# Ternary feed-forward: three levels of a Hadamard transform by additions, products of 256 columns, and a ring of three blocks

**Trace summary.** One profiled execution on the slowest core, in us unless ns is written; L12 is line 12 of the kernel. 1 busy time (PEld: TensorE's weight loads), 2 busy tenths in 40 slices (PEclk: granted clock), 3 DMA queues, 4 the chain that ended last, 5 costly groups with the idle time before them and its releaser, 6 DMA issues. The chain is left out here.

```text
span 2345.9 us, 35426 instructions
## 1 busy us (share of the span) xinstructions
PE 2001.3 (85%) x12000; PEld 774.5 (33%) x12000; DVE 1525.2 (65%) x2422; ACT 1273.5 (54%) x1901; POOL 1346.2 (57%) x887
## 2 busy tenths in 40 slices
PE   3999999999999966999885989998996529999970
PEld 1222222222222222444431222232221525666640
DVE  5555555555555557676556777787773886777758
ACT  2576666687777554554421666666664414545520
POOL 2687878887888754666604222323221657888850
PEclk9999999999999988999995999999998559999995
DMA  3122222122222047000003133322330226777738
GB/s 104 33 65 74 69 69 65 43 69 75 63 69 60 20 125 199 1 1 1 1 1 78 42 57 65 64 60 51 56 61 12 79 83 195 219 230 220 231 125 347
DMA packets 165111, 204.25 MB, mean 87 GB/s; under 512 B 40908, under 2 KB 113100, under 8 KB 162776
## 3 DMA queue, kind: packets, MB, share of 16 engines
q1 hardware_dynamic: 143976, 163.33, 24.8%
q0 software_dynamic: 15360, 33.60, 4.5%
q10 hardware_dynamic: 5616, 5.32, 0.7%
HBM read 158.81 MB, written 59.85 MB: 93 GB/s over the span
## 5 line engine op out<-in xcount | busy, mean ns | idle before, releaser
L700 DVE TENSOR_REDUCE a_negmax<-a_ps_max 128x2 f32<-128x1024 f32 x256 | 312.1, 1219 | 213.4 <-PE a_ps_max L477 213.4
L1158 DVE TENSOR_REDUCE a_negmax<-a_ps_max 128x1 f32<-128x512 f32 x512 | 328.3, 680 | 104.2 <-PE a_ps_max L999 103.6
L1105 ACT ACTIVATE a_probs<-a_ps_st 128x512 f32<-128x512 f32 x512 | 276.4, 597 | 165.9 <-PE a_ps_st L1026 165.4
L618 ACT ACTIVATE a_probs<-a_ps_st 128x1024 f32<-128x1024 f32 x256 | 262.4, 1025 | 164.0 <-PE a_ps_st L497 164.0
L430 POOL TENSOR_TENSOR a_added_up<-a_added_up,a_probs 128x1024 f32<-128x1024 f32 x128 | 301.8, 2358 | 10.1 <-ACT a_probs L618 7.7
L508 PE MATMUL a_ps_o<-a_probs,a_values 128*64 128x512 f32 x1024 | 276.2, 618 | 0.0
L430 POOL TENSOR_TENSOR a_added_up<-a_probs 128x1024 f32<-128x1024 f32 x64 | 150.5, 2352 | 152.1 <-ACT a_probs L618 152.0
L999 PE MATMUL a_ps_max<-a_k_st,a_q_st 96*128 96x512 f16 x512 | 204.5, 400 | 31.3 <-issue 26.0
L1026 PE MATMUL a_ps_st<-a_q_st,a_k_st 97*128 97x512 f16 x512 | 198.4, 392 | 1.4 <-ACT a_probs L1105 1.3
L43 PE MATMUL s_gu<-s_xT,s_gu_h 128*128 128x384 f16 x768 | 189.0, 329 | 1.9 <-DVE s_xT L2324 1.9
L954 POOL TENSOR_TENSOR a_heads_out<-a_plain,a_inverse 128x512 f32<-128x512 f32 x32 | 40.8, 1275 | 251.1 <-DMA a_inverse<-a_dram_inverse 242.6
(11 more groups left out here) (456 smaller groups left out, 4371.0 us busy)
## 6 DMA issues: line engine op xcount, KB each, us to landing
s_raw<-in_guT SPq DMA_DIRECT2D x32, 768.0 KB, 4.9
m_y_tok<-f_nothing SPq DMA_DIRECT2D x16, 1024.0 KB, 10.1
c_yg<-m_y_tok SPq DMA_DIRECT2D x16, 1024.0 KB, 7.9
a_inverse<-a_dram_inverse SPq DMA_DIRECT2D x124, 128.0 KB, 3.0
a_ctx_in<-in_ctx SPq DMA_DIRECT2D x32, 256.0 KB, 3.0
a_w_raw<-in_wgT SPq DMA_DIRECT2D x32, 256.0 KB, 3.0
a_w_raw<-in_wuT SPq DMA_DIRECT2D x32, 256.0 KB, 3.0
a_w_raw<-in_wdT SPq DMA_DIRECT2D x32, 256.0 KB, 2.7
```

The lines of the kernel that those rows point to most:

```text
L618: act.activation(probs[:, s % RING, :, :], ps_st[:, :, :], ACT.Exp).then_inc(exped, 1)
L700: dve.tensor_reduce(negmax[:, v % 2, :, i % KD], ps_max[:, :, :], AX.X, ALU.max, negate=True).then_inc(maxed, 1)
L1105: act.activation(probs[:, s // HG % 3, s % HG, :], ps_st[:, s % BANKS, :], ACT.Exp, scale=DH1 ** -0.5).then_inc(exped, 1)
L1158: dve.tensor_reduce(negmax[:, g % 2, at:at + 1], ps_max[:, i % BANKS, :], AX.X, ALU.max, negate=True).then_inc(maxed, 1)
```

**Old kernel.**

| what | value |
|---|---|
| profiled execution, its own time / its span | 2348.01 us / 2345.9 us |
| granted TensorE clock, mean of the span | 0.931 |
| feed-forward, from the cast of `had` to the first memset of the next stage | 868.3 to 1232.2 us |
| TensorE, VectorE, ScalarE, GpSimd busy in 1040 to 1080 us | 39.52, 28.41, 21.02, 28.79 us of 40 |
| the same in 1160 to 1200 us | 29.73, 19.96, 14.07, 8.70 us of 40 |
| start of one transform product to the start of the next | 0.21 us |
| silu of a chunk; scaling of its gate; its write to `h` | 627; 684; 686 ns |

**Computes.**

```python
def act_quant(x):          # per token, 8 bits
    scale = 128. / clip(max(abs(x), -1), 1e-5)
    return clip(round(x * scale), -128, 127) / scale

def fwht(x):               # Walsh-Hadamard transform over the last dimension
    n = x.shape[-1]; h = 1
    while h < n:
        x = x.reshape(-1, n // (2 * h), 2, h)
        a, b = x[..., 0, :], x[..., 1, :]
        x = stack([a + b, a - b], -2).reshape(-1, n); h *= 2
    return x / sqrt(n)

gate = act_quant(x) @ ternary(w_gate).T        # 512 -> 2048
up   = act_quant(x) @ ternary(w_up).T          # 512 -> 2048
inter = silu(gate) * up
y = act_quant(fwht(inter)) @ ternary(w_down).T # 2048 -> 512
```

**Patch.** A third level is made by additions: the results of two quads (`h3`) are added on VectorE and subtracted on GpSimd (`last_level`), so the products with `had` have 256 columns in place of 512, and each output column is a sum of four products in place of eight. The halves `hh` and `hl` lie in a ring of three blocks of eight chunks in place of two blocks of sixteen. The transform of a tile begins 23 slots behind in place of 19. Quad 1 and the last quad go to VectorE beside 0, 2 and 3. Each tile's peaks are taken over 1024 columns twice in place of 512 four times. `xn`, `xq` and `gscale` have one buffer each; the first four tiles use `h3` and `h2` in their place.

```diff
-    LAG = 19
+    LAG = 23
-    VECTOR_BLOCKS = (0, 2, 3)
+    VECTOR_QUADS = (0, 1, 2, 3, CH // NB - 1)
+    PAIRS = CH // (2 * NB)
-        had = sb("had", [P, NA, NA * P], F16)
+        had = sb("had", [P, 2, 2 * P], F16)
-        hh, hl = sb("hh", [P, 2, NC_, G * P], F16), sb("hl", [P, 2, NC_, G * P], F16)
+        h3, hb = (sb(n, [P, 2, NB, G * P], F32) for n in ("h3", "hb"))
+        hh, hl = sb("hh", [P, 3, 2 * NB, G * P], F16), sb("hl", [P, 3, 2 * NB, G * P], F16)
-        HIGH_AT = {NB * A + (6 if A in VECTOR_BLOCKS else 7 if A == 1 else 5): A for A in range(CH // NB)}
+        SUM_AT = {{0: 10, 1: 18}.get(p, 8 * p + 11): p for p in range(PAIRS)}
...
             elif step == 2:
                 eng.wait_ge(paired, 2 * A + 2)
-                need(eng, low_done, A)
-                eng.tensor_tensor(hb[:, 0:2, :], h2[:, 0:2, :], h2[:, 2:4, :], ALU.add).then_inc(butterflied, 1)
+                need(eng, summed, A // 2)
+                need(eng, differed, A // 2)
+                eng.tensor_tensor(h3[:, A % 2, 0:2, :], h2[:, 0:2, :], h2[:, 2:4, :], ALU.add).then_inc(crossed, 1)
...
+        def last_level(eng, p, part, op, done):
+            eng.wait_ge(crossed, 4 * p + 4)
+            need(eng, low_done, 2 * (p - 1) + part + 1)
+            eng.tensor_tensor(hb[:, part, :, :], h3[:, 0, :, :], h3[:, 1, :, :], op).then_inc(done, 1)
...
         # GpSimd
-            for A in range(CH // NB):
-                if A not in VECTOR_BLOCKS:
-                    for step in range(4):
-                        butterflies(pool, A, step)
-                g, blk = A // NA, slice(NB * (A % NA), NB * (A % NA) + NB)
-                pool.wait_ge(high_done, A + 1)
-                pool.tensor_tensor(hl[:, g % 2, blk, :], hb[:, :, :], hh[:, g % 2, blk, :], ALU.subtract).then_inc(low_done, 1)
+            for p in range(PAIRS):
+                for A in (2 * p, 2 * p + 1):
+                    if A not in VECTOR_QUADS:
+                        for step in range(4):
+                            butterflies(pool, A, step)
+                last_level(pool, p, 1, ALU.subtract, differed)
+                for part in range(2):
+                    par, blk = chunks_of(p, part)
+                    pool.wait_ge(high_done, 2 * p + part + 1)
+                    pool.tensor_tensor(hl[:, par, blk, :], hb[:, part, :, :], hh[:, par, blk, :], ALU.subtract).then_inc(low_done, 1)
...
         # TensorE, transform
-                block_products(nc, ps_f[:, bb, :], [(x[:, g % 2, NB * a + bb, tokens(t)], had[:, a, :]) for a in range(NA) for x in (hh, hl)],
-                               True, True).then_inc(f_done, 1)
+                for part in range(2):
+                    last = block_products(nc, ps_f[:, bb, 2 * P * part:2 * P * part + 2 * P],
+                                          [(x[:, (2 * g + a) % 3, NB * part + bb, tokens(t)], had[:, a, :]) for a in range(2) for x in (hh, hl)], True, True)
+                last.then_inc(f_done, 1)
...
         # ScalarE: one slot after the sum, behind silu(n)
-                if n in HIGH_AT:
-                    high(HIGH_AT[n])
+                if n - 1 in SUM_AT:
+                    high(SUM_AT[n - 1], 0)
+                    high(SUM_AT[n - 1], 1)
+            def high(p, part):
+                par, blk = chunks_of(p, part)
+                act.wait_ge((summed, differed)[part], p + 1)
+                if p >= 3:
+                    act.wait_ge(f_done, NC_ * ((p - 3) // 2 + 1))
+                act.activation(hh[:, par, blk, :], hb[:, part, :, :], ACT.Copy).then_inc(high_done, 1)
...
         # VectorE, at the end of slot n, behind combine_up(n)
+                if n in SUM_AT:
+                    last_level(dve, SUM_AT[n], 0, ALU.add, summed)
```

More of the change, by code:

```diff
@@ L1230, in ternary_ffn @@
         wd = wq[:, 2, :].rearrange("p (k n) -> p k n", k=NC_)
-        had = sb("had", [P, NA, NA * P], F16)
+        had = sb("had", [P, 2, 2 * P], F16)
         ones = sb("ones", [P, P], F32)
-        xn = sb("xn", [P, 2, D], F32)
-        xq = sb("xq", [P, 2, D], BF16)
+        xn = sb("xn", [P, D], F32)
+        xq = sb("xq", [P, D], BF16)
         xqT = sb("xqT", [P, 2, KD, G * P], BF16)
@@ L1238, in ternary_ffn @@
         adiag = sb("adiag", [P, G, P], F32)
-        gscale = sb("gscale", [P, 2, G * P], F32)
+        gscale = sb("gscale", [P, G * P], F32)
         gate = sb("gate", [P, 2, G * P], F32)
-        h, h2, hb = (sb(n, [P, NB, G * P], F32) for n in ("h", "h2", "hb"))
-        hh, hl = sb("hh", [P, 2, NC_, G * P], F16), sb("hl", [P, 2, NC_, G * P], F16)
-        peak = sb("peak", [P, 2, NB], F32)
+        h, h2 = (sb(n, [P, NB, G * P], F32) for n in ("h", "h2"))
+        h3, hb = (sb(n, [P, 2, NB, G * P], F32) for n in ("h3", "hb"))
+        hh, hl = sb("hh", [P, 3, 2 * NB, G * P], F16), sb("hl", [P, 3, 2 * NB, G * P], F16)
+        peak = sb("peak", [P, 2, 2], F32)
         small = sb("small", [P, 2, 6], F32)
@@ L1254, in ternary_ffn @@
         (const_in, const_set, had_set, shifted, normed, amax_step, amax_ready, x_rounded, xq_ready, diag_ready, x_tposed, xT_kept, spread, gs_ready,
-         g_done, u_done, gate_scaled, silued, h_ready, paired, butterflied, high_done, low_done, f_done, peaked, peak_step, scale_ready, rounded,
+         g_done, u_done, gate_scaled, silued, h_ready, paired, crossed, summed, differed, high_done, low_done, f_done, peaked, peak_step, scale_ready, rounded,
          q_ready, q_tposed, qT_kept, y_done, y_added, nothing_set, lower_cleared) = (sem(n) for n in (
              "const_in const_set had_set shifted normed amax_step amax_ready x_rounded xq_ready diag_ready x_tposed xT_kept spread gs_ready "
-             "g_done u_done gate_scaled silued h_ready paired butterflied high_done low_done f_done peaked peak_step scale_ready rounded "
+             "g_done u_done gate_scaled silued h_ready paired crossed summed differed high_done low_done f_done peaked peak_step scale_ready rounded "
              "q_ready q_tposed qT_kept y_done y_added nothing_set lower_cleared").split())
@@ L1261, in ternary_ffn @@
         tokens = lambda t: slice(P * t, P * t + P)
+        normal_rows = lambda k: h3[:, 0, k, :] if k < G else xn[:, :]
+        rounded_rows = lambda k: h2[:, k, :].bitcast(BF16)[:, 0:D] if k < G else xq[:, :]
         def banks(n):
@@ L1297, in ternary_ffn @@
         SLOTS = range(LAG + 4 * B)
-        HIGH_AT = {NB * A + (6 if A in VECTOR_BLOCKS else 7 if A == 1 else 5): A for A in range(CH // NB)}
+        SUM_AT = {{0: 10, 1: 18}.get(p, 8 * p + 11): p for p in range(PAIRS)}
         @block.sync
         def _(sp):
-            sp.dma_start(hb[:, :, :].rearrange("p a n -> p (a n)"), d["had"]).then_inc(const_in, 16)
+            sp.dma_start(hb[:, 0, 0, :], d["had"]).then_inc(const_in, 16)
             sp.wait_ge(nothing_set, 1)
@@ L1315, in butterflies @@
                 eng.wait_ge(h_ready, NB * A + NB)
-                need(eng, butterflied, 2 * A)
+                need(eng, crossed, 2 * A)
                 eng.tensor_tensor(h2v[:, :, 0, :], hv[:, :, 0, :], hv[:, :, 1, :], ALU.add).then_inc(paired, 1)
@@ L1321, in butterflies, with chunks_of @@
                 eng.wait_ge(paired, 2 * A + 2)
-                need(eng, low_done, A)
-                eng.tensor_tensor(hb[:, 0:2, :], h2[:, 0:2, :], h2[:, 2:4, :], ALU.add).then_inc(butterflied, 1)
-            else:
-                eng.tensor_tensor(hb[:, 2:4, :], h2[:, 0:2, :], h2[:, 2:4, :], ALU.subtract).then_inc(butterflied, 1)
+                need(eng, summed, A // 2)
+                need(eng, differed, A // 2)
+                eng.tensor_tensor(h3[:, A % 2, 0:2, :], h2[:, 0:2, :], h2[:, 2:4, :], ALU.add).then_inc(crossed, 1)
+            else:
+                eng.tensor_tensor(h3[:, A % 2, 2:4, :], h2[:, 0:2, :], h2[:, 2:4, :], ALU.subtract).then_inc(crossed, 1)
+        def last_level(eng, p, part, op, done):
+            eng.wait_ge(crossed, 4 * p + 4)
+            need(eng, low_done, 2 * (p - 1) + part + 1)
+            eng.tensor_tensor(hb[:, part, :, :], h3[:, 0, :, :], h3[:, 1, :, :], op).then_inc(done, 1)
+        def chunks_of(p, part):
+            return p % 3, slice(NB * part, NB * part + NB)
         @block.gpsimd
@@ L1334, in _ @@
             pool.wait_ge(xq_ready, G)
-            pool.tensor_copy(had[:, :, :].rearrange("p a n -> p (a n)"), hb[:, :, :].rearrange("p a n -> p (a n)")).then_inc(had_set, 1)
-            for A in range(CH // NB):
-                if A not in VECTOR_BLOCKS:
-                    for step in range(4):
-                        butterflies(pool, A, step)
-                g, blk = A // NA, slice(NB * (A % NA), NB * (A % NA) + NB)
-                pool.wait_ge(high_done, A + 1)
-                pool.tensor_tensor(hl[:, g % 2, blk, :], hb[:, :, :], hh[:, g % 2, blk, :], ALU.subtract).then_inc(low_done, 1)
+            pool.tensor_copy(had[:, :, :].rearrange("p a n -> p (a n)"), hb[:, 0, 0, :]).then_inc(had_set, 1)
+            for p in range(PAIRS):
```

(46 more changed lines are left out.)

**Predicted.** It took the ring of `h`, with the next quad's butterflies queued behind sum, high parts and low parts, to bound the steady part: five cycles +61 us, start about +9, tail about 0, so +70 us, 2412 us, range 2375 to 2438.

**After the run.** Change in run time: +3.2%.

The changed kernel takes 2418.70 us (median of 4, from 2415.31 to 2420.18) against 2341.82 us before: ratio 1.0318, 95% interval 1.0305 to 1.0331, so 77 us slower. Its profiled execution took 2415.31 us, with a span of 2413.4 us.

A forecast was written before the change was run, and what follows sets the result against it.

The forecast's parts named there:

- TensorE only looked full: Steady part of the feed-forward: TensorE looks full, but the slot rhythm is also held by a ring through GpSimd and VectorE.
- the ring of `h`: Steady feed-forward: GpSimd must finish a quad's first two butterfly steps before VectorE may overwrite `h`; two quads take 38.03 us.
- The saving of 3.4 us a tile: Transform products on TensorE: 32 of 512 columns become 32 of 256, freeing about 3.4 us a tile, 55 us altogether.
- a sum of 52.7: New cycle of a pair, from one released `h` write to the next: terms give 52.7 us, taken as 51 for overlap.
- Three slots of chunks: Term of the new pair cycle, counted twice: three slots take 12.7 us each time.
- 2.3 + 3.7 + 1.9 + 8.2: Wait before the next quad's butterflies: sum 2.3, measuring to silu 3.7, first high part 1.9, two low parts 8.2 us.
- The five cycles were to cost 61 us: Between quads 4 and 14: five pair cycles of 51 us in place of 38.8 add 61 us.
- The start: Start: an added VectorE quad, two sums and a first wait, less the low-part wait before the first transform; about +9 us.
- The end, from quad 14 on: Tail: four more slots cancel the shorter transforms, about 0.
- The way to the other side: GpSimd's late low parts fall into slack, ring near 19 us a quad or 17; about 2315 us; faster given 7%.

**Why the prediction was right.**

The forecast was 2412 us; measured were 2418.7. The main cause is an order of waits: GpSimd makes the low parts of a pair before it reads the next quad of `h`, and these low parts wait for a sum on VectorE and high parts on ScalarE that are placed late. With GpSimd's order alone altered, so that the low parts stand behind the next quad's butterflies, the same work took 2360.8 us beside 2345.0 of the kernel before: of the 77 us that the change costs, about 61 are that order (56 by the profiled executions). A cycle below is a cycle of two quads, and the five cycles run from the first butterfly of quad 4 to that of quad 14 on GpSimd.

- That TensorE only looked full, beside a ring that holds the pace as well, was half right. Before the change it was busy 37.55 of 38.03 us of a cycle of two quads, and the forecast set the ring of `h` beside it. With half the transform products left out of the kernel before, which saves TensorE 55 us, the time fell by 33 us, and VectorE's waits for GpSimd ahead of the `h` writes grew from 4.9 to 18.8 us in the five cycles. So TensorE had a hold of its own on the cycle, and the ring took over when its work was halved.
- The saving of 3.4 us a tile is what the transform products show: they start 0.11 us apart in place of 0.21 and take 34 us less of TensorE in the five cycles. The forecast had no term for the granted clock, which fell from 1.00 to 0.85; the other products took 13 us more by it, and TensorE's busy time fell by 20 us only.
- The cycle was put at 51 us after a sum of 52.7; it is 50.6 in the mean of five. Three slots of chunks were put at 12.7 us (before the change 13.45, from 1043.72 to 1057.17); from the `h` write that ends at 1058.65 to the one that ends at 1071.17 they take 12.5. From the quad's last chunk (1089.27) to its first butterfly (1104.94) the forecast had 2.3 + 3.7 + 1.9 + 8.2 = 16.1 us; the trace has 15.7. This one term makes most of the loss, and the same wait falls from 15.7 us to 0.1 when the low parts go behind. Whole, that cycle takes 51.7 us beside the sum of 52.7. The step from 52.7 down to 51 had no row behind it and came out by some luck: the mean lies below 51.7 because the first cycle takes 48.7 us and the last two 50.5 and 50.4.
- The five cycles were to cost 61 us and cost 59.0. With the sum and the high parts placed one slot earlier, and all else kept, they fell from 253.1 to 238.9 us.
- The start was put at +9 us. The first step of quad 4 comes 10.6 us later (942.20 to 952.75), and as the stage also begins 2.1 us earlier in that execution, the stretch is 12.7 us longer. The end, from quad 14 on, was put at 0 and is +2.0. Together the stage takes 73.7 us more, beside a forecast of 70. The medians differ by 77 us and the two profiled executions by 67: that of the kernel before lies 6 us above its median and that of the changed one 3 us below. So where the last few microseconds between 73.7 and 77 lie is not known.
- The way to the other side, 2315 us with low parts that fall into slack, did not come. The kernel before with TensorE's saving alone takes 2312 us, so that figure was a fair one for the gain without the chain.

Left open: 16 us of loss remain with the order mended, where the saving alone brought 33 us of gain, so 49 us lie between these two kernels. In the profiled executions they are 22.5 us in the five cycles, 8.0 in the start and 19.7 from quad 14 on. In the cycles the traces show four first butterflies held up by a sum on VectorE (2.0 us each), a wait for rounding behind the high parts, and transforms that wait for low parts. What each is worth, and how much the third level's work and the four more slots of lag cost, no run shows.

**What to carry to other kernels.**

GpSimd took its operations here in the order in which they were queued: the butterfly that frees `h` started 15.7 us after its data was there, right behind two low parts that had waited for others. So put the operation that frees a shared buffer ahead of one that waits for two other engines, even where both must be done. Before you take work off an engine that looks full (here 37.55 of 38.03 us), look for a ring that turns at nearly the same pace, and work out the new ring with its longest queue; here 55 us of saved TensorE time were worth 33 us alone, and the order on GpSimd cost about 61. If an engine's work grows by 22 us and the stretch by 59, look at what its queue waits for before you look for a slow operation.

**What the runs showed of the hardware.**

In these runs VectorE and GpSimd shut each other out where both read two inputs from SBUF. In the changed kernel the first sum on VectorE met GpSimd's difference. The timelines, GpSimd and then VectorE:

```profile
898.09 4.51 POOL L1336 TENSOR_TENSOR f_hb<-f_h 128x2048 f32<-128x2048 f32 x1 [31.34 <-DVE f_h L1330]
```

```profile
899.12 5.63 DVE L1336 TENSOR_TENSOR f_hb<-f_h 128x2048 f32<-128x2048 f32 x1
```

The sum takes 2.29 us elsewhere. Here it ends at 904.75, 2.15 us behind the end of GpSimd's operation at 902.60: it hardly moved until then. In the kernel whose low parts stand behind the next quad's butterflies it is the other way round: VectorE's sum starts at 1024.96, and GpSimd's first step, begun at 1025.12, takes 4.33 us and not 2.35. The Trainium skill, "SBUF — State Buffer", section "Who interferes with whom", has the same: a VectorE instruction with two SBUF inputs contends with a GpSimd one that reads SBUF, and issue order decides which of the two blocks. The trace agrees, with 3.3 us lost by the later VectorE operation and 2.0 us by the later GpSimd one.

TensorE's granted clock fell with its waits: 1.00 in the five cycles before, 0.85 after, a mix of the levels 1.2 and 2.4 GHz. Two groups of four gate or up products in its timeline, the first behind 13.26 us of idle time:

```profile
1058.71 1.89 PE L43 MATMUL f_gu<-f_xqT,wq 128*128 128x512 bf16 x4 [13.26 <-DVE f_h L1570]
...
1067.53 1.04 PE L43 MATMUL f_gu<-f_xqT,wq 128*128 128x512 bf16 x4 [0.25 <-DVE f_gate L1561]
```

The same work takes 1.89 us behind the long wait and 1.04 us later on. This follows the wait and did not make it: with the low parts behind the next quad's butterflies, the clock was 0.93 in the five cycles, with the same products. Nor did it lengthen the chain here: from the first to the fourth `h` write of a quad it is 12.52 us behind the long wait and 12.53 us in the next quad, where the products ran at the higher level.
